# Own instruction orders for the first images and for the outputs of the seventh, in a two-stage attention kernel

**Trace summary.** How to read it: one execution, slowest core, us unless ns; L and a number is a source line. 1 busy time by engine, 2 the same in 40 slices (tenths; PEclk the granted TensorE clock), 3 DMA queues, 4 the chain that set the end, 5 groups by cost and what they waited for, 6 DMA issues and landing times.

```text
span 687.7 us, 15145 instructions
## 1 busy us (share of the span) xinstructions
PE 593.7 (86%) x5859; PEld 429.9 (63%) x5859; DVE 473.2 (69%) x765; ACT 349.5 (51%) x486; POOL 196.9 (29%) x194
## 2 busy tenths in 40 slices
PE   2475587689999999999999999999999999649987
PEld 2254265346877677757775777668776767327756
DVE  4445246868886878687868788688868794664562
ACT  2522425097518852686348652875278513651363
POOL 5602221132046023513342314420460342001203
PEclk9795798599999999999999999999999999879999
DMA  5042132212332332243042323224223132201101
GB/s 160 0 124 62 43 83 82 62 38 64 108 74 66 78 93 71 63 108 93 23 107 76 84 61 92 68 57 112 68 68 82 33 74 64 72 1 39 49 0 62
DMA packets 40308, 47.53 MB, mean 69 GB/s; under 512 B 6848, under 2 KB 32320, under 8 KB 40256
## 3 DMA queue, kind: packets, MB, share of 16 engines
q1 hardware_dynamic: 36960, 43.47, 24.0%
q10 hardware_dynamic: 3296, 3.34, 1.4%
HBM read 10.09 MB, written 8.39 MB: 27 GB/s over the span
## 4 chain that ended last, share of the span: by engine, by line
PE 64%; DVE 16%; ACT 6%; issue 5%; SPq 4%; DMA 3%; POOL 1%; ACTq 0%; DVEq 0%; POOLq 0%
PE pb L253 9%; PE pb L254 8%; PE pb L255 8%; PE pa L253 7%; PE pa L255 6%; PE pa L254 6%; PE pa L491 4%; DVE max_neg L925 4%; PE pb L557 4%; PE pa L464 3%; PE pb L539 3%; SPq L321 3%; DVE ast L827 2%; PE pa L393 2%; PE pb L393 2%
## 5 line engine op out<-in xcount | busy, mean ns | idle before, releaser
L253 PE MATMUL pb<-v_h,e_h 128*128 128x257 f16 x464 | 127.5, 275 | 0.0
L255 PE MATMUL pb<-v_h,e_l 128*128 128x257 f16 x464 | 126.5, 273 | 0.0
L254 PE MATMUL pb<-v_l,e_h 128*128 128x257 f16 x464 | 126.1, 272 | 0.0
L925 DVE TENSOR_REDUCE max_neg<-pb 128x1 f32<-128x1024 f32 x64 | 77.5, 1211 | 55.6 <-PE pb L539 55.1
L940 DVE TENSOR_TENSOR e_l<-e,e_h 128x1024 f16<-128x1024 f32 x64 | 77.8, 1223 | 17.1 <-ACT e L749 15.5
L758 ACT ACTIVATE qk_h<-pb,y_fac 128x256 f32<-128x256 f32 x58 | 27.5, 474 | 109.9 <-DVE y_fac L947 109.6
L1097 POOL TENSOR_TENSOR y<-qk_h,y 128x256 f32<-128x256 f32 x64 | 46.3, 727 | 118.1 <-ACT qk_h L758 118.0
L749 ACT ACTIVATE e<-pb,f_energy 128x1024 f32<-128x1024 f32 x64 | 71.3, 1114 | 16.1 <-PE pb L557 16.1
L1078 POOL TENSOR_TENSOR xb<-xin,bias 128x2048 f32<-128x2048 f32 x8 | 36.7, 4588 | 125.9 <-DVE x L905 125.9
L1083 POOL TENSOR_TENSOR before_turn<-before_turn,a_rinv 128x1024 f32<-128x1024 f32 x16 | 30.6, 1912 | 128.3 <-DVE a_rinv L886 128.3
L253 PE MATMUL pa<-a_nh,wqkv_h 128*128 128x512 f16 x128 | 49.9, 389 | 13.1 <-DVE before_turn L896 7.3
(11 more groups left out here) (136 smaller groups left out, 1373.4 us busy)
## 6 DMA issues: line engine op xcount, KB each, us to landing
xin<-in_x SPq DMA_DIRECT2D x16, 512.0 KB, 4.6
diag<-qkT SPq DMA_DIRECT2D x64, 128.0 KB, 2.3
diag<-turned SPq DMA_DIRECT2D x64, 128.0 KB, 2.4
turned<-before_turn SPq DMA_DIRECT2D x128, 64.0 KB, 2.0
out<-y SPq DMA_DIRECT2D x24, 256.0 KB, 2.1
out<-y ACTq DMA_DIRECT2D x8, 256.0 KB, 2.1
q_stack<-qk_hl SPq DMA_DIRECT2D x8, 128.0 KB, 2.3
k_stack<-qk_hl SPq DMA_DIRECT2D x8, 128.0 KB, 2.4
```

The costliest lines, as they stand in the source:

```text
L253: nc.tensor.matmul(out_ap, lh, rh, start=start, stop=False)
L254: nc.tensor.matmul(out_ap, lh, rl, start=False, stop=False)
L255: return nc.tensor.matmul(out_ap, ll, rh, start=False, stop=stop)
L925: nc.vector.tensor_reduce(max_neg[:, it:it + 1], pb[:, 0:2, :].rearrange("p a n -> p (a n)"), X, ALU.max, negate=True).then_inc(b_max, 1)
```

**Timings so far.**

| | us |
|---|---|
| median of 3 runs | 689.38 (687.95 to 689.65) |
| the profiled execution, its own time | 689.47 |
| span of the profiled execution | 687.7 |
| TensorE busy, matmul | 593.7 (86% of the span) |
| VectorE busy | 473.2 (69%) |
| ScalarE busy | 349.5 (51%) |

**Task.**

```python
# stage a: 32 rows of 32 tokens, 8 heads of 32; softmax over the 32 keys of a row
q, k, v = split(_gn(x) @ w_qkv)
x = x + (softmax(q k^T * 32**-0.5) v) @ w_proj + b_proj
# stage b: all 1024 tokens of the image, q and k of 32 channels, v of 256
n = _gn(x)
q, k, v = n @ Wq, n @ Wk, n @ Wv
x = x + gamma * (softmax(k q^T) v)
```

**Change tried.** The generic steps up to and with `first(0)` give way to hand-ordered lists, one for each engine. In them the first image is loaded in two halves ahead of the weights, on two queues; stage a's projections of image 1 stand between image 0's scores and its outputs; image 0's regrouping copies are issued half by SyncE and half by ScalarE; and stage b's values of image 0 are projected ahead of its energies instead of in `second(0)`. New helpers choose PSUM banks for the first images. For image 6, outputs 0 to 3 (128 rows each) get the banks of `pa` and move from `first(7)` into `second(6)`, by blocks of keys, behind the exponentials, before and after the two group matmuls of image 7's normalisation; outputs 4 to 7 stay between the energies, half an output for each. Image 7's outputs 6 and 7 get other banks. The arithmetic is unchanged.

```diff
-            for i in range(-1, 2):
-                peeled(first, i)
-                peeled(second, i)
+            peeled(second, 0)
+            peeled(first, 1)
+            peeled(second, 1)
...
+        def turn_bank(k, b, j):
+            if k == "a":
+                return pb[:, j, :] if image(b, 1) else pa[:, j, :]
+            return pb[:, 2 + j % 2, :]
+        def group_bank(k, b, which):
+            if k == "b":
+                return pb[:, 2 + which, 0:CT]
+            return pb[:, 2 + which, 384:384 + CT] if image(b, 1) else pa[:, 1 + 2 * which, 384:384 + CT]
+        def proj_bank(b, j):
+            return pb[:, 2 + j % 2, :] if image(b, 0) else pa[:, 2 + j % 2, :]
...
+        def next_to_last(b):
+            return isinstance(b, int) and b == IMAGES - 2
         def result_bank(b, it):
             if last_image(b):
-                it = it % 6
-                return pa[:, it, :] if it < 4 else pb[:, it - 2, :]
+                return pa[:, it, :] if it < 4 else pb[:, (it - 2) % 4, :]
+            if next_to_last(b) and it < 4:
+                return pa[:, it, :]
             return pb[:, 2 + it % 2, :]
...
+        def a_regroup(eng, b, rs):
+            eng.wait_ge(a_ol, nth(b, 2, 2))
+            eng.nop(nofuse=True)
+            after(eng, a_y, nth(b, 4, 0))
+            eng.nop(nofuse=True)
+            for r in rs:
+                for s in range(4):
+                    eng.dma_start(o_dst[32 * s:32 * s + 32, r], o_src[32 * r:32 * r + 32, :, s]).then_inc(a_ox, 16)
...
+            sp.dma_start(xin[:, 0:TPC, :], x_v[0, 0:TPC].rearrange("t p c -> p t c")).then_inc(a_load[0], 16)
             for n, w in enumerate((wq1, wq1, wk1, wk1)):
                 sp.dma_start(wqk1_f[:, :, n * 32:(n + 1) * 32], w.rearrange("(a p) n -> p a n", p=P)).then_inc(s_wqk1, 16)
-            load(0)
-            sp.wait_ge(s_pool, 6)
-            second(-2, False, False, False, True)
+            sp.dma_start(wp_f, w_proj.rearrange("(a p) n -> p a n", p=P)).then_inc(s_wp, 16)
+            load(1)
+            sp.wait_ge(s_pool, 2)
+            sp.nop(nofuse=True)
+            k_spread(0, 0)
+            k_spread(0, 1)
+            p_spread(0, 0)
+            p_spread(0, 1)
+            k_spread(1, 0)
+            k_spread(1, 1)
+            a_regroup(sp, 0, (0, 1))
+            load(2)
+            p_spread(1, 0)
+            p_spread(1, 1)
+            b_stacks(0)
...
-                        pe.wait_ge(b_part, nth(b, 8, it - 5))
+                        pe.wait_ge(b_exp, nth(b, 8, 8))
+                elif next_to_last(b) and it < 4:
+                    pe.wait_ge(b_el, nth(b, 8, jts[-1] + 1))
+                elif next_to_last(b):
+                    if it >= 6:
+                        pe.wait_ge(b_part, nth(b, 8, it - 1))
...
                 for it in range(4):
-                    if o and not last_image(i - 1): b_output(i - 1, it, b, range(0, 4))
+                    if o and b and not next_to_last(i - 1): b_output(i - 1, it, b, range(0, 4))
+                    if next_to_last(i - 1): b_output(i - 1, 4 + it // 2, b, range(it % 2 * 4, it % 2 * 4 + 4))
                     if b and it == 2: b_energy(i, 1, m)
-                    if o and not last_image(i - 1): b_output(i - 1, it, b, range(4, 8))
+                    if o and b and not next_to_last(i - 1): b_output(i - 1, it, b, range(4, 8))
                     if f and it == 1: transposes("a", i + 2, range(4))
                     if b and it >= 1: b_energy(i, (0, 2, 3)[it - 1], m)
                 for it in range(4, 8):
...
                         if it >= 6: b_output(i - 1, it, b)
                         continue
-                    if o: b_output(i - 1, it, b, range(0, 4))
+                    if next_to_last(i - 1): b_output(i - 1, 4 + it // 2, b, range(it % 2 * 4, it % 2 * 4 + 4))
+                    elif o: b_output(i - 1, it, b, range(0, 4))
                     if m and it == 5: a_output(i + 1, f, 0)
                     if f and it == 5: group_var("a", i + 2)
                     if m and it == 6: a_output(i + 1, f, 1)
                     if b and it == 7: b_energy(i, it, m)
-                    if o: b_output(i - 1, it, b, range(4, 8))
+                    if o and not next_to_last(i - 1): b_output(i - 1, it, b, range(4, 8))
                     if b and it < 7: b_energy(i, it, m)
...
+            def outputs_behind(b, jts, its=range(6)):
                 for jt in jts:
                     if jt == 0:
                         pe.wait_ge(b_vl, nth(b, 4, 4))
-                    for it in range(6):
+                        pe.wait_ge(a_ol, nth(IMAGES, 2, 0))
+                    for it in its:
                         b_output(b, it, False, (jt,))
...
-                if b: b_project_v(i, (0,))
+                if b and not image(i, 0): b_project_v(i, (0,))
                 if b: b_max_rows(i)
-                if b: b_project_v(i, (1,))
+                if b and not image(i, 0): b_project_v(i, (1,))
                 if b: b_energy_T(i, 0)
-                if b: b_project_v(i, (2,))
...
+                if next_to_last(i): outputs_behind(i, (0,), (0, 1))
                 if b: b_energy_T(i, 4)
...
+                    if next_to_last(i) and j == 0: outputs_behind(i, (4, 5, 6), (0, 1))
                     if m and j == 2: group_var("b", i + 1)
                     if f: a_project_v(i + 2, (j,))
                     if m and j == 0: group_mean("b", i + 1)
+                    if next_to_last(i) and j == 0:
+                        outputs_behind(i, (7,), (0, 1))
+                        outputs_behind(i, (0, 1), (2, 3))
+                    if next_to_last(i) and j == 2: outputs_behind(i, range(2, 8), (2, 3))
...
+            transposes("a", 0, range(4))
+            pe.wait_ge(s_group, 16)
+            group_mean("a", 0)
+            group_var("a", 0)
             pe.wait_ge(s_wmax, 1)
             nc.tensor.transpose(pb[0:5, 0, 0:P], wmax[:], ident[:]).then_inc(s_wmaxT, 1)
             pe.wait_ge(s_diag, 1)
             nc.tensor.matmul(pb[:, 1, 0:5], ones5[:], wmax_diag[:], start=True, stop=True).then_inc(s_unit_ps, 1)
-            first(-2, False, False, False, True)
+            transposes("a", 1, range(4))
             pe.wait_ge(s_ready, 1)
-            second(-2, False, False, False, True)
+            a_project_qk(0, 0, range(4))
+            a_project_qk(0, 1, (0, 1))
+            group_mean("a", 1)
+            a_project_qk(0, 1, (2, 3))
+            a_project_v(0, (0,))
+            group_var("a", 1)
+            a_project_v(0, (1, 2, 3))
+            a_scores(0)
+            a_project_qk(1, 0, range(4))
+            a_project_qk(1, 1, range(4))
+            a_output(0, True, 0)
+            a_output(0, True, 1)
+            a_project_v(1, range(4))
+            a_scores(1)
             pe.wait_ge(s_ready, 5)
+            a_projection(0, True, range(4))
+            transposes("b", 0, range(4))
+            group_mean("b", 0)
+            group_var("b", 0)
             pe.wait_ge(s_pool, 6)
             pe.wait_ge(s_ident, 1)
+            for c in range(CHUNKS):
+                b_project_qk(0, True, c)
+            transposes("a", 2, range(4))
+            b_project_v(0, range(4))
+            for it in range(3):
+                b_energy(0, it, True)
+            group_mean("a", 2)
+            a_output(1, True, 0)
+            b_energy(0, 3, True)
+            group_var("a", 2)
+            a_output(1, True, 1)
+            for it in range(4, 8):
+                b_energy(0, it, True)
             all_steps(pe, first, second)
...
+            copy_T("a", 0, range(4))
+            normalise("a", 0, (0,))
             act.wait_ge(s_unit, 1)
             weights_high((0,))
-            first(-2, False, False, False, True)
+            normalise("a", 0, (1,))
+            a_copy_q(0, 0)
+            copy_T("a", 1, range(4))
+            a_copy_q(0, 1)
+            a_copy_v(0, (0, 1))
             weights_high(range(1, 5))
-            second(-2, False, False, False, True)
+            a_copy_v(0, (2, 3))
+            normalise("a", 1)
+            a_exponential(0, 0)
+            a_exponential(0, 1)
+            a_copy_q(1, 0)
+            a_copy_q(1, 1)
+            a_out_high(0)
+            a_copy_v(1, (0, 1))
+            a_regroup(act, 0, (2, 3))
+            a_copy_v(1, (2, 3))
+            a_exponential(1, 0)
+            copy_T("b", 0, range(4))
+            a_exponential(1, 1)
+            normalise("b", 0)
+            b_qk_high(0)
+            copy_T("a", 2, range(4))
+            b_v_high(0, range(4))
+            normalise("a", 2)
+            a_out_high(1)
...
+            stats("a", 0)
+            weight_maximum(slice(0, 1))
+            group_mean("a", 0)
+            weight_maximum(slice(1, 5)).then_inc(s_wmax, 1)
...
+            a_copy_k(0, 0)
+            stats("a", 1)
+            group_mean("a", 1)
+            a_copy_k(0, 1)
+            group_scale("a", 1)
             weights_low(range(1, 5))
```

(111 more changed lines are left out.)

80 lines of the change are left out of this document (39 added, 41 removed).

**After the run.** New time over old: 0.9956, so close to no change.

The change made the kernel faster, but only a little: 685.24 us (682.85 to 691.09) against 688.88 us (687.59 to 691.09), medians of 20 runs each, a ratio of 0.9956 with a 95% interval of 0.9939 to 0.9974. The forecast was 664 us, with a range from 652 to 676. The profiled execution took 684.56 us, its span is 682.8 us.

A forecast was written before the change was run, and what follows sets the result against it. TensorE was taken to bound the steady state, but not the fill (one image's latency chain) or near the end, where the change acts. Gains of 16 + 4 + 5 = 25 us gave 664 us, between 652 and 676.

The forecast's parts named there:

- the 20 that were added up for it: Fill and image 0's transposed energies: 16 us less up to the copied row maxima, plus 4 us from moved values.
- an expected gain of 5 us: End, 626 to 648 us: image 7's energies take 17 us instead of 22 with half of the outputs gone.
- With half of the outputs gone VectorE's maxima pace it: Image 7's energies, 626 to 648 us: about 2 us for each energy, 17 us instead of 22.
- no net gain: The 17 us ahead of image 7's energies: outputs fill gaps and may hold the clock, group variance about 2 us later.
- priced at 2 us: Ahead of image 7's energies: the moved outputs push the group variance back by about 2 us.
- the step that ended at 144.85 ends near 128: 16 us less: Fill, to image 0's copied row maxima: earlier energies, then 16 to 20 us for eight energies with maxima and hand-over.
- instead of 5: Fill, image 0's first projection: starts at about 22 instead of 26.80 us with the image loaded first, 5 us less.
- instead of 13: Fill, image 0's output projection: starts near 76 instead of 89.18 us.
- where 5 were counted: Fill, image 0's sixteen copies: issued from two queues, this ends about 5 us earlier.
- where I had allowed about 3: Fill, output projection to first energy: transposes of image 2 and the value projection add about 3 us to 30.
- the 19 that I had put in: Fill, image 0's energies to copied row maxima: from near 109 to near 128 us, within 16 to 20 us.
- the term of 4 us: Image 0's transposed energies: 48 value matmuls leave the TensorE-bound step, worth up to 6 us, 4 counted.

The follow-up runs named there:

- the fill alone: The kernel before with only the change's fill, image 6's outputs and image 7's banks as before: 682.78 us against 689.26, ratio 0.9894.
- The tail part of the change alone: The kernel before with only the change's edits for image 6's outputs and image 7's banks, fill as before: 694.21 us against 689.26, ratio 1.0056.

**Why the prediction was wrong, point by point.**

The direction was right and the size was not: 25 us were expected, 3.6 us came (685.24 us against 688.88). Of the 21 us that are missing, about 13 are missing in the fill and 8 to 9 at the end. The main cause is that up to the last transposed energy of the first image the fill became 7.2 us shorter (165.92 to 158.69) instead of the 20 that were added up for it; at the end, banks that came free too late turned an expected gain of 5 us into a loss of 2.5 us (682.78 us with the fill alone against 685.24 in all) to 4 us (by the ratios to the kernel before).

**The end: the step that failed was "With half of the outputs gone VectorE's maxima pace it, about 2 us for each energy: 17 us instead of 22".** The main cause of the loss there is the order of VectorE's list, which the change left as it was: the factor of each output of the seventh image stays between the maxima of the eighth, although half of the outputs now come earlier. A bank is free only after factor and scaled copy, so two later outputs waited 2.46 and 2.09 us for them, and the energies behind them in TensorE's list waited too. First to last energy went from 18.4 to 19.8 us. The tail part of the change alone made the kernel 0.56% slower, the fill alone made it 1.06% faster (682.78 us against 689.26). With the factors in the order of the outputs, and the group variance ahead of the outputs that wait for an exponential, the whole kernel took 676.82 us, 1.86% faster than before, and first to last energy took 14.0 us with a maximum every 2.00 us. These two orders were changed together; by the traces 5.8 of the 6.6 us that this won up to the last of these energies lie between the energies, where the factors stand. So the mechanism that I predicted exists, and in the right order it gains 5 to 6 us against the fill alone, about what I had written; the prediction looked at the engine that does the moved work, not at the lists of the engines that free its banks.

**The stretch ahead of these energies: "no net gain" was a little too good.** From the eighth image's statistics to its first energy it took 17.4 us before and 19.3 with the change, although the granted clock rose from 0.70 to 0.90. The group variance waited behind outputs which needed the last exponential's low part, 5.9 us from statistics to scale input instead of 2.6. That I had seen and priced at 2 us; it was 3.4. Putting the variance first brought these 3.4 us back at the scale input, but only 0.8 us at the first energy, because the outputs then held up the next projection. By the trace the 1.1 us that remain are the moved work itself; no run took it out alone.

**The fill: the step that failed was "the step that ended at 144.85 ends near 128: 16 us less".** That step is the copy of image 0's row maxima into an operand of its transposed energies. It came 7.6 us earlier, at 137.25, and the miss is spread over four terms. The first projection started 2.1 us earlier instead of 5: VectorE's maxima of the weights stand between the statistics and the scale, and ScalarE's high part of the weights comes behind two normalised tiles, so the weights' low part, done at 24.7 us, set the start. At the output projection 8.5 us were won instead of 13. The two queues did shorten the issue of the sixteen copies, 0.6 us each, from some 10 us (77.51 to 87.7) to 6.4 (71.08 to 77.48), but from the first issue to the projection they saved 2.0 us (11.7 to 9.6) where 5 were counted: SyncE could start its half only at 72.32, behind eight copies for image 1, and the last copy took 3.71 us from its issue to landing instead of 1.99. On the way to the first energy 3.7 us were lost again where I had allowed about 3, and the energies up to the copied row maxima took 22.4 us instead of the 19 that I had put in.

Two of these losses were tried. On the way to the first energy, image 1's probabilities on GpSimd slowed VectorE's cast from 0.43 to 1.27 us and the subtraction from 0.69 to 2.28. With image 1's softmax put later, and its copies behind those of image 0 in SyncE's list, both were short again, and the first energy came 6.2 us earlier (4.0 of it after image 0's last residual). Yet 3.2 us were left at the first transposed energy (1.0 after the residual), because image 1's transposes and image 2's statistics then stood before the maxima; in all the kernel took 683.70 us against 689.26, not clearly less than with the whole change. How much of the 4.0 us the casts make and how much the copies was not separated. The Trainium skill, "SBUF — State Buffer", section "Who interferes with whom", says that VectorE and GpSimd share one pair of SBUF ports as an exclusive lock that the loser waits for. The trace agrees: the cast began at 96.76 us under a GpSimd instruction that ends at about 97.8, and ended at 98.03. During the energies, image 1's 128 output matmuls looked exposed; moved behind the energies, they saved only 0.6 us there, as TensorE's granted clock fell from 0.72 to 0.54. They then took 5.2 us behind the energies, ScalarE copied them ahead of the row maxima, the first transposed energy came 4.4 us later, and the kernel lost all that the change had won (690.18 us against 690.18). What is left of the miss in that stretch lies, by the trace, in hand-overs between TensorE at its lower clock and VectorE, and in image 2's statistics between the maxima; how much each takes was not separated.

**Values ahead of the energies: the term of 4 us was zero.** I took image 0's first step of transposed energies as bound by TensorE and counted the 48 value matmuls that left it. The premise fits the traces: TensorE was busy for 20.34 of 20.40 us before and 20.74 of 20.80 with the change. But 24 of the 48 had stood ahead of the step, in time in which TensorE otherwise waits, and the other 24 are worth 2.6 us at full clock (twelve of them took 1.3 us, 146.36 to 147.67). The lower clock took these back: with the change the first 5.8 us of the step ran at a granted clock of 0.51, where it had been 1.00, and first to last transposed energy took 20.4 us against 20.0. With the values put back the clock was 1.00 again and the stretch took 20.0 us; the kernel took 686.16 us against 690.18, no slower than with the whole change by what can be measured.

**What held.** The own order of the first images is faster; serial issue of copies was on the path and a second queue shortens it; the gain of the fill passes through the steady images nearly undiminished (7.6 us after the fill, 6.6 at the seventh image); and with the other half of the outputs gone the maxima do pace the energies, once the factors stand in the right place.

**What to carry to other kernels.**

When work moves to another place in one engine's list, move its consumers in the other engines' lists as well: here factors of 0.16 us each in their old places lengthened eight energies from 14.0 to 19.8 us. In a fill, a chain of one image is shortened only by what doesn't come back on the same engine a few microseconds later, so sum the work of the other images that must be done before the same point, instead of subtracting each wait. Matmuls taken out of a step that TensorE fills need not shorten it: count which of them really stood in it, and compare the granted clock with and without them, here 1.00 and 0.86.

**What the runs showed of the hardware.**

Fewer matmuls between hand-overs made the ones that remained slower: with 24 instead of 148 TensorE instructions in some 19 us, the granted clock was 0.54 instead of 0.72, and a pair of energy matmuls stayed at 1.01 us. Image 0's first transposed energy took 0.60 us with value matmuls just ahead of it, and 1.03 us where they had been moved away and TensorE had been idle for most of the 3.8 us before (busy for 1.01). A VectorE cast from float32 to float16 (128 x 512) took 0.43 us alone and 1.27 us against a GpSimd multiplication of 1.9 us, and the subtraction behind it 2.28 instead of 0.69 us.
